# Scores for maxima and for exponentials issued in pairs of heads from different halves of the array

## The diff under test

`scores_for_max` and `scores` are split into a part that waits and a part that issues one tile. The new `scores_pair` issues a head for the maxima and a head for the exponentials in turn, tile by tile; the two are always of different parity. The loop is reordered to fit: `scores` run later by about one head, `mix` of three rounds before moves ahead of the first pair, `stack` units move between the pairs, the output projection of the first sequence moves behind the scores of its rounds, and ScalarE takes the exponential (G - 1, 2) ahead of `put_maxima(G)`. The last two heads' scores, (7, 2) and (7, 3), are issued again behind the loop: the loop ends with (7, 2) and a new line adds (7, 3), and the two lines that were there stay.

```diff
--- before.py
+++ after.py
@@ -566,9 +566,10 @@
                 stacks = STACKED_IN.get(G + 1, ())
 
                 early = 1 if G % 2 else 2
+                if G:
+                    exp(G - 1, 2)
                 put_maxima(G)
                 if G:
-                    exp(G - 1, 2)
                     exp(G - 1, 3)
                 if G == 1:
                     upper(1, 1)
@@ -895,45 +896,40 @@
             stack(0, range(4))
             norm_apply(0, 1, rstd_ready, xh_ready)
 
-            pending = ()
+            finish = None
             for G in range(GROUPS):
 
 
                 maxima(G, 0)
                 if 1 <= G <= NT:
                     rotate(1, G - 1)
-                if pending:
-                    pending[0]()
+                if finish:
+                    finish()
                 maxima(G, 1)
-                if pending:
-                    pending[1]()
                 if G == 0:
                     modulation(1, mb[1][:, 0, 0:2 * KD * NB])
                 if G == NT:
                     values(1)
                 stack(1, STACKED_IN.get(G, ())[:1])
                 maxima(G, 2)
-                pending = ()
                 if G >= 3:
-                    turn, invert, *pending = normalise(G - 3)
+                    turn, invert, scale, finish = normalise(G - 3)
+                    turn()
+                    invert()
                 if G == 0:
                     values(0)
                 maxima(G, 3)
-                if G >= 3:
-                    turn()
                 stack(1, STACKED_IN.get(G, ())[1:])
                 if G >= 3:
-                    invert()
+                    scale()
                 if G == GROUPS - 2:
 
-                    for finish in pending:
-                        finish()
-                    pending = ()
+                    finish()
+                    finish = None
             residual(0)
             norm_stats(1, 0, x2_ready, bn2_s)
             norm_mean(1, 0, bn2_s, mv2_ready)
-            for finish in pending:
-                finish()
+            finish()
             turn, invert, scale, turn_back = normalise(GROUPS - 3)
             turn()
             invert()
@@ -1043,7 +1039,8 @@
                                                   tok[:, t, a, c:c + 2].rearrange("p h e -> p (h e)").bitcast(F32), ident[:])
                     ins.then_inc(tq_done, 1)
 
-            def scores_for_max(G, h):
+            def for_max(G, h):
+
                 b, gr = divmod(G, NG)
                 p, j = 2 * gr + h // 2, h % 2
                 r = slice(SLOT * j, SLOT * (j + 1))
@@ -1053,11 +1050,10 @@
                 if HG * G + h >= 2:
 
                     pe.wait_ge(maxed, HG * G + h - 1)
-                for t in range(NT):
-                    a = mm(s1[:, j, t], stk[r, 0, p, tile(b, t)], stk[r, 1, p, seq(b)])
-                a.then_inc(s1_done, 1)
-
-            def scores(G, h):
+                return lambda t: mm(s1[:, j, t], stk[r, 0, p, tile(b, t)], stk[r, 1, p, seq(b)])
+
+            def for_exp(G, h):
+
                 b, gr = divmod(G, NG)
                 p, j = 2 * gr + h // 2, h % 2
                 r = slice(SLOT * j, SLOT * (j + 1))
@@ -1072,9 +1068,27 @@
                 elif HG * G + h >= 2:
 
                     pe.wait_ge(exped, HG * G + h - (3 if G == GROUPS - 1 else 1))
+                return lambda t: mm(score_bank(G, h)[:, t], stk[r, 1, p, tile(b, t)], stk[r, 0, p, seq(b)])
+
+            def scores_for_max(G, h):
+                head = for_max(G, h)
                 for t in range(NT):
-                    a = mm(score_bank(G, h)[:, t], stk[r, 1, p, tile(b, t)], stk[r, 0, p, seq(b)])
+                    a = head(t)
+                a.then_inc(s1_done, 1)
+
+            def scores(G, h):
+                head = for_exp(G, h)
+                for t in range(NT):
+                    a = head(t)
                 a.then_inc(s2_done, 1)
+
+            def scores_pair(of_max, of_exp):
+
+                one, other = for_max(*of_max), for_exp(*of_exp)
+                for t in range(NT):
+                    a, b = one(t), other(t)
+                a.then_inc(s1_done, 1)
+                b.then_inc(s2_done, 1)
 
             def maxima_t(G):
                 pe.wait_ge(maxed, HG * (G + 1))
@@ -1245,61 +1259,54 @@
             project_qk(1, 0, range(KD))
             scores_for_max(1, 0)
             project_qk(1, 0, (KD,))
-            stack(0, range(6, 8))
             scores_for_max(1, 1)
-
-
-
 
             for G in range(1, GROUPS + 1):
                 stacks = STACKED_IN.get(G, ())
                 maxima_t(G - 1)
-                if G % 2:
-                    stack(1, stacks[:1])
+                if G == 1:
+                    stack(0, range(6, 8))
+                if G >= 3:
+                    mix(G - 3, 1)
+                if G == 1:
+                    scores_for_max(G, 2)
+                elif G < GROUPS:
+                    scores_pair((G, 2), (G - 2, 3))
+                else:
+                    scores(G - 2, 3)
+                stack(1, stacks[:1])
                 if G == 1:
                     project_qk(1, 1, (0,))
                 if G == NT:
-                    scores(G - 2, 2)
                     project_v(1)
                 if G < GROUPS:
-                    scores_for_max(G, 2)
-                if G > NT:
-                    scores(G - 2, 2)
-                if G >= 2:
-                    scores(G - 2, 3)
+                    scores_pair((G, 3), (G - 1, 0))
+                else:
+                    scores(G - 1, 0)
+                stack(1, stacks[1:])
                 if G == 1:
                     project_qk(1, 1, (1,))
-                if G < GROUPS:
-                    scores_for_max(G, 3)
-                if G % 2:
-                    stack(1, stacks[1:])
-                if G >= 3:
-                    mix(G - 3, 1)
-                if G % 2 == 0:
-                    stack(1, stacks[:1])
-                if GROUPS - 2 <= G < GROUPS:
+                if G == GROUPS - 1:
                     project_out(0, 0, WO_IN[G])
+                if G < GROUPS - 1:
+                    scores_pair((G + 1, 0), (G - 1, 1))
+                else:
+                    scores(G - 1, 1)
+                if G == 1:
+                    project_qk(1, 1, (KD,))
+                if 2 <= G < GROUPS:
+                    mix(G - 2, 0)
+                if G < GROUPS - 1:
+                    scores_pair((G + 1, 1), (G - 1, 2))
+                else:
+                    scores(G - 1, 2)
+                if G == GROUPS - 2:
+                    project_out(0, 0, WO_IN[G])
+                    project_out(0, 1, WO_IN[G])
                 if G == GROUPS - 1:
                     project_out(0, 1, WO_IN[G])
-                if G % 2 == 0:
-                    stack(1, stacks[1:])
-                if G == 1:
-                    scores_for_max(G + 1, 0)
-                scores(G - 1, 0)
-                if G < GROUPS - 1 and G % 2 == 0:
-                    scores_for_max(G + 1, 0)
-                if G == 1:
-                    project_qk(1, 1, (KD,))
-                scores(G - 1, 1)
-                if 1 < G < GROUPS - 1 and G % 2:
-                    scores_for_max(G + 1, 0)
-                if 2 <= G < GROUPS:
-                    mix(G - 2, 0)
-                if G + 1 < GROUPS:
-                    scores_for_max(G + 1, 1)
-                if G == GROUPS - 2:
-                    project_out(0, 1, WO_IN[G])
-
+
+            scores(GROUPS - 1, 3)
             scores(GROUPS - 1, 2)
             scores(GROUPS - 1, 3)
             transpose_in(xh, 0, XT_BANK[1][0], xh2_ready, xt2_done)
```

## The program it belongs to

```python
B, S, D = 16, 256, 256          # 16 heads of 16
q = apply_rotary(split_heads(h @ wq + bq)); k = apply_rotary(split_heads(h @ wk + bk))
v = split_heads(h @ wv + bv)
scores = einsum('bhqd,bhkd->bhqk', q, k) / sqrt(16)
attn = softmax(scores, axis=-1)
x = residual + einsum('bhqk,bhkd->bhqd', attn, v) @ wo + bo
```

## Where the time went without the edit

| | us |
|---|---|
| median of 3 runs | 115.8 (115.55 to 116.04) |
| the profiled execution's own time | 115.85 |
| its span on the slowest core (cores 110.5 to 114.1) | 114.1 |
| busy: TensorE, VectorE, ScalarE, GpSimd | 106.2, 78.1, 66.0, 45.8 |
| chain that ended last | TensorE 86%, ScalarE 5%, DMA 3%, issue 2% |

### One profiled run, no edit

The page is one execution under the profiler, slowest core; times in us unless marked ns, Lnnn a source line. Parts: engine busy times, 40 slices in busy tenths (PEclk is TensorE's granted clock), DMA queues, the critical chain, the costliest instruction groups (busy, mean ns, idle before and its releaser), DMA issues.

```text
span 114.1 us, 2114 instructions; the slowest of 8 cores (110.5 to 114.1 us)
## 1 busy us (share of the span) xinstructions
PE 106.2 (93%) x733; PEld 82.4 (72%) x733; DVE 78.1 (68%) x201; ACT 66.0 (58%) x146; POOL 45.8 (40%) x72
## 2 busy tenths in 40 slices
PE   5199999999999999999999999999799999999990
PEld 5068889498599666587747655564449799999990
DVE  1378484219899886668978988788683596669711
ACT  4286000269065596688988896878987791325200
POOL 8205216233335085293990093399260047400000
PEclk9999999656999999999999999999959999999999
DMA  1998893910000000000000000000000000020011
GB/s 34 268 247 237 245 372 127 292 62 6 3 0 0 0 0 0 3 6 0 3 0 0 6 0 0 0 0 9 0 0 0 0 6 3 0 91 1 6 46 46
DMA packets 4647, 6.04 MB, mean 53 GB/s; under 512 B 918, under 2 KB 3353, under 8 KB 4636
## 3 DMA queue, kind: packets, MB, share of 16 engines
q1 hardware_dynamic: 4628, 5.89, 16.8%
q10 hardware_dynamic: 8, 0.01, 0.0%
HBM read 5.37 MB, written 0.52 MB: 52 GB/s over the span
## 4 chain that ended last, share of the span: by engine, by line
PE 86%; ACT 5%; DMA 3%; issue 2%; DVE 1%; ACTq 0%
PE s L962 40%; PE mb L962 24%; PE po L962 11%; PE mb L1042 4%; DMA prob<-in_bias_row 3%; PE s L1042 3%; PE mb L1087 2%; ACT prob L514 2%; ACT stk L521 1%; PE mb L980 1%; PE s L980 1%; DVE nmax L789 1%; ACT wp_both L531 1%; ACT brow_r L528 1%; ACT brow_r L529 0%
## 5 line engine op out<-in xcount | busy, mean ns | idle before, releaser
L789 DVE TENSOR_REDUCE nmax<-s 128x2 fp32r<-128x512 f32 x32 | 21.3, 686 | 4.6 <-PE s L962 4.0
L962 PE MATMUL s<-stk 64*128 64x256 f32 x128 | 20.7, 317 | 1.3 <-ACT stk L521 0.6
L962 PEld LDWEIGHTS s<-stk 64*128 64x128 f32 x128 | 13.9, 185 | 10.0 <-issue 6.1
L514 ACT ACTIVATE prob<-s 128x512 f32<-128x512 f32 x32 | 17.6, 603 | 2.3 <-PE s L962 2.1
L521 ACT CAST stk<-mb 1x256 fp32r<-1x256 f32 x32 | 11.6, 364 | 4.4 <-PE mb L1087 3.9
L962 PE MATMUL s<-ones_r 128*128 128x256 f32 x42 | 10.8, 431 | 1.3 <-POOL eps_rms L294 1.3
L962 PE MATMUL mb<-w_hi,stk 128*128 128x256 f32 x64 | 11.9, 283 | 0.0
L962 PEld LDWEIGHTS s<-ones_r 128*128 128x128 f32 x42 | 9.5, 328 | 1.9 <-POOL eps_rms L294 1.3
L962 PE MATMUL po<-prob,val 128*32 128x256 f32 x128 | 10.7, 421 | 0.0
L962 PEld LDWEIGHTS mb<-w_hi,stk 128*128 128x128 f32 x64 | 10.0, 188 | 0.0
L593 ACT ACTIVATE prob<-s,vec 128x256 f32<-128x256 f32 x16 | 7.1, 471 | 5.0 <-PE s L962 5.0
(11 more groups left out here) (180 smaller groups left out, 236.2 us busy)
## 6 DMA issues: line engine op xcount, KB each, us to landing
ada_both<-in_ada SPq DMA_DIRECT2D x2, 512.0 KB, 8.5
w_raw<-in_w SPq DMA_DIRECT2D x1, 1024.0 KB, 10.9
wp_both<-in_w SPq DMA_DIRECT2D x1, 1024.0 KB, 5.2
prob<-in_wqkv SPq DMA_DIRECT2D x1, 768.0 KB, 7.4
wp_both<-in_wproj_t SPq DMA_DIRECT2D x1, 512.0 KB, 4.7
X<-in_x SPq DMA_DIRECT2D x2, 256.0 KB, 7.8
prob<-in_wo SPq DMA_DIRECT2D x1, 256.0 KB, 8.1
out<-rot SPq DMA_DIRECT2D x1, 256.0 KB, 2.1
```

The costliest lines, as they stand in the source:

```text
L514: nc.scalar.activation(prob[:, G % 2, h], score_bank(G, h), ACT.Exp, scale=1.0 / float(np.sqrt(HD))).then_inc(exped, 1)
L789: v.tensor_reduce(nmax[:, G % 2, :, c:c + 1], s1[:, h % 2], AX.X, ALU.max, negate=True).then_inc(maxed, 1)
L962: return nc.tensor.matmul(o, lhs, rhs, start=start, stop=stop, skip_group_check=True)
```

## Forecast, written ahead of the run

TensorE was taken to set the pace, with 86% of the chain of waits. Rounds 1 and 2 gave -0.6, rounds 3 to 6 0, the tail +1.2 less 0.3 for the clock: +0.3 us, so 116.1 us, range 114.8 to 117.3.

## On the chip

The kernel now needs 3.1% more time.

| | before | after |
|---|---|---|
| median, us | 115.92 (115.55 to 116.24, 4 runs) | 119.59 (118.68 to 120.1, 4 runs) |
| the profiled execution, us | 115.85 | 120.1 |
| its span on the slowest core, us | 114.1 | 118.3 |

The ratio is 1.0309, with a 95% interval of 1.0238 to 1.038: the change makes the kernel 3.7 us slower.

A forecast was written before the change was run, and what follows sets the result against it.

The forecast's parts named there:

- A pair takes as long as one head, and pairing gains little: Score matmuls on TensorE: a pair issued in turn takes about 0.43 us, as one head alone; a round's 1.8 us becomes 1.7.
- Rounds 1 and 2 gain 0.6 us: The heads of round 1 and the lone ones of round 2 gain about 0.6 us together.
- Rounds 3 to 6 are even: Rounds 3 to 6: the small pairing gain stands against the second pair's wait for ScalarE's maxima copies; counted as 0.
- the wait for the maxima copies: Second pair of a round waits until about 2.3 us after the maxima's transposes; TensorE has 1.3 to 1.9 us other work.
- Rounds 7 and 8 lose 1.2 us by the late output projection: Tail: output projection's last matmuls end about 4.8 us into round 7 instead of 2.5, so xh's transposes start 1.2 us later.
- The forecast's own terms: Round 7: projection ends about 4.8 us in; residual and normalisation take 4.2 us from there to xh.
- 0.3 us comes back through the clock: Tail: 0.3 us of the 1.2 us loss taken back, since TensorE may wait at full clock instead of running at 0.74.
- The two heads of scores issued twice are hidden: Tail: the repeated scores, 0.4 us, hide in the wait for xh.

## Afterwards

### Why the prediction was wrong

The forecast was 116.1 us, with up to 117.3 us in its range; the kernel takes 119.59 us. The main cause of the slowdown is the order of the loop, not the pairing: with the changed order and no pairs the kernel took 119.53 us (ratio 1.03, interval 1.0247 to 1.0353), and with the old order and pairs where they fit it took 116.16 us (ratio 1.0006, interval 0.9972 to 1.0041). In the changed order TensorE, which passes the waits of its program in turn, stands at score heads whose inputs ScalarE is still copying: its waits between the second sequence's projection and the transposes of xh grew from 0.9 to 5.9 us, and some 4.4 us of these stand ahead of such heads. Round times below run from one turning of the maxima to the next, medians of the 8 cores.

- **A pair takes as long as one head, and pairing gains little: right.** Four matmuls of a pair take 0.43 us, as two of one head did. Heads in different halves issued one after the other take 0.44 us: neighbourhood is enough. With pairs in the old order rounds 3 to 6 took 19.83 us against 19.62, so they gained nothing. The single starts say why the order of issue is indifferent. In the kernel with the changed order and no pairs, one group of two heads has its starts at 57.21, 57.22, 57.44 and 57.44 us; the third is the one that signals the end of the first head, so the second belongs to the second head, though the program has it behind. So the starts of the two halves alternate, whichever way the heads are issued. The Trainium skill, "TensorE: Matmul & The Clock Gate", in its section on the mechanism of row and column tiling, has matmuls in different row groups run at the same time, and all matmuls start and end in program order. The distances agree with the first; the starts do not agree with the second, and the measurement decides. The signals of the two heads did rise in program order, at 57.73 and 57.77 us.
- **Rounds 1 and 2 gain 0.6 us: wrong, and the largest miss.** Together with the stretch ahead of them, from the second sequence's projection on (round 0, out of which two stack units moved into round 1), they lost 1.32 us: 14.46 us before, 15.78 after. I counted the matmul groups that merge and did not follow ScalarE's program. Two stack units had moved behind the turning of the maxima, while ScalarE's copies of them stay ahead of the maxima copies; TensorE then waited 1.06 us. With the units moved back, rounds 0 and 1 fell only from 9.57 to 9.21 us, and a wait of 0.53 us stayed; it fits that head (0, 0) itself now comes right behind copies that take 1.49 us, which was not tried by itself. In round 2 the stack units waited 0.24 us for the rotated keys and 0.63 us for the values; placed behind the values' projection, they let the round fall from 6.21 to 5.55 us.
- **Rounds 3 to 6 are even: wrong, by 0.96 us.** I had the wait for the maxima copies about right: forecast 2.3 us behind the turning, measured 2.20 us in round 6. I had left out the chain of transposes on TensorE, copy on ScalarE and the next sequence's first head on TensorE. The last stack unit stood right ahead of its reader, which cost a wait of 0.68 us in rounds 3 and 5. With the units one step earlier these rounds fell from 5.40 to 4.69 us, and below the 5.03 us of before. Rounds 4 and 6 lost 0.11 us each, and the two tied waits account for 0.14 of these 0.22 us: without the tie they took 4.61 and 5.03 us.
- **Rounds 7 and 8 lose 1.2 us by the late output projection: right in size, in part by luck.** They lost 1.21 us. The forecast's own terms, the projection's end at 4.8 us and 4.2 us from there to xh against 7.63 us before, give 1.4. The residual started at 5.08 us, later than forecast, but from its start to the end of xh it took 3.71 us instead of the 4.24 us of before. With the projection back in its place the two rounds returned 0.66 us; by the timeline what is left comes from the scores that start behind the last maxima copies.
- **0.3 us comes back through the clock: wrong.** The granted clock of 0.74 was read on one core; before, only cores 3 and 7 fell to the lower level (0.50) there, and the rest of the kernel took 31.96 and 31.99 us on them, 31.59 to 31.75 on the six others. In the changed kernel six cores fell, although TensorE waits for xh there. Yet what follows the transposes of xh took 0.47 us longer for another reason: cores 3 and 7, now at full clock, took 32.04 and 32.07 us, as long as the six at the lower clock (32.01 to 32.22). On them TensorE waits 0.61 us for VectorE's part h_lo of the next input, which ends 3.87 us behind the start of the transposes instead of 3.46. With the output projection alone back this stretch took 31.66 us. So the late projection cost about 0.4 us more, behind xh, which the forecast had left out.
- **The two heads of scores issued twice are hidden: right.** Rounds 7 and 8 were 8.84 us with and without them. With the output projection early they would show: round 8 took 3.41 us with them and 3.18 us without, beside the other parts.

With three parts of the order changed again (the first sequence's stack units and the output projection back in their places, the second sequence's stack units ahead of the work that waits on them), the repeated scores left out and the pairs kept, the kernel took 116.95 us, 0.36 to 1.2 us above before by the interval. In the stretches 0.37 us of that shows, against before: lost are 0.51 in rounds 0 and 1, 0.11 in each of rounds 4 and 6, 0.32 in rounds 7 and 8 and 0.22 behind them; gained are 0.22 in round 2 and 0.34 in each of rounds 3 and 5. The rest may lie ahead of round 0, where the cores differ by more than that; it was not settled. ScalarE's exponential ahead of the maxima copies was not tried by itself either; in the traces the copies start 0.63 us behind the turning in rounds 2 to 6, 0.47 before.

### What to carry to other kernels

Where two small matmuls use different halves of the array, it is enough that they are neighbours; issuing them tile by tile in turn bought nothing more here (119.59 us with pairs, 119.53 without), and tying their waits only adds. When the order of an in-order engine is changed, follow each chain that leaves it and comes back (transpose, copy on another engine, reader) and ask how much work lies in between, and read the other engine's program order too. Placing the transposes early was worth 0.7 us in each of two rounds, while the pairs shortened no round.

### What the runs showed of the hardware

A wait of TensorE may cost more than its length. In the changed kernel TensorE waits 1.05 us in round 1 on all eight cores, and none of them lost the full clock there. In two kernels that share this wait two of eight cores did: with the output projection back rounds 1 and 2 took 2.6 us longer on them, with the second sequence's stack units early 2.9 us. No core fell there in the two kernels whose wait was 0.53 us. That the wait brings the fall about is not shown: TensorE was busy again for about 1.2 us before it. The Trainium skill, "TensorE: Matmul & The Clock Gate", in its section on the oscillation of the clock gate, has kernels with waits for data between bursts of matmuls fall back and pay each time. With the units early, core 0 agrees in what a fall costs, with 0.50 granted from 48 to 54 us, but six of eight cores with the same wait kept the full clock.

Matmuls in different halves of the array need not start in program order, although their signals rise in it: the second head's first matmul started at 57.22 us, ahead of the first head's second at 57.44 us. In the kernel with the changed order and no pairs 19 groups of four on each core show this. The one that does not has its second head held up by a copy.

A lone head after other work takes 0.43 us for its two matmuls, and four matmuls in one half take 0.67 us (49.10 - 48.43, round 1 of before), so two more cost 0.24 us, and an estimate from these two is that about 0.2 us belongs to the start of the group. Eight matmuls in both halves took the same 0.67 us (65.92 - 65.25). So few long groups are cheaper than many short ones, and a group that uses both halves is cheaper than one that uses a single half, as long as none of its heads has to wait.
